# Fused two-layer transformer step: key and row masks, clip and scale, the second norm's place, and K rows on another queue

## Chip, core and metric

The kernel runs on one NeuronCore of a Trainium2 chip, as one program. The metric is the time of one execution on the device, in microseconds (us).

## The reference, cut to what matters

x has 8 batches of 256 tokens with 128 features. Four residual steps follow each other, each on a LayerNorm of x:

```
x = x + L0_xattn(layernorm(x), ctx, ctx)   # 16 heads of 8; blocks of 64 queries see 128 keys in a band; softmax
x = x + L0_ffn(layernorm(x))               # quantised: 128 -> 512, conv of 3 taps, silu, 512 -> 128
x = x + L1_xattn(layernorm(x), ctx, ctx)   # no softmax, so it is folded into one 128x128 matrix per batch
x = x + L1_ffn(layernorm(x))               # 16 experts, top 4 of 2 of 4 groups, and a shared expert
# in L0_xattn, with r the query and c the key of a block:
band  = (c >= r) & (c <= r + 64)
valid = band & ((block > 0) | (c >= 64))
# in L0_ffn, for each token:
scale = 127.0 / clip(max(abs(x)), 1e-05)
```

## The kernel before, in words

Engines are told by these names: TensorE (PE, its weight loads PEld), VectorE (DVE), ScalarE (ACT), POOL (GpSimd), SP (the queue that issues most transfers). Each engine has its own list of instructions, written out by hand, and semaphores (`have`, line 107) tie them together. A batch is 256 tokens, held as two tiles of 128. The program is a software pipeline over the 8 batches. Step t of the loop handles three batches at once: the attention of batch t (stage 1), the FFN, second attention and experts of batch t-1 (stage 2), and the first norm, projections and row maxima of batches t+1 and t+2. There are the setup with a first iteration for batch 0, full iterations t = 1 to 6 (2 to 5 as a loop), t = 7 without a next batch, and t = 8 with stage 2 alone.

**Row units** (`row_unit`, L864). To get each query's maximum, scores are first made with queries on partitions. A unit is one of 8 per batch: k // 4 picks the half t of the tokens, and 4 heads share a bank. L876 writes the mask (identity times `mask_s`, 4 x 96 columns, `start=True`), then 16 small products L882 add the scores. VectorE's `row_max` (L1414) takes the maxima. Units are threaded between the experts' products (`experts`, L1103).

**Key pairs** (`key_pair`, L893). The scores for the softmax are made with keys on partitions. For block n of 4, L901 writes the mask into both banks A[0] and A[1] (identity times `mask_t`, 128 x 512, twice), then L906 adds 8 heads in each bank: heads 0 to 7 from rows 0 to 49 of K and Q, heads 8 to 15 from rows 64 to 113. Both sides hold the numbers as sums of three bfloat16 parts. ScalarE takes the exponentials (L598), `values` (L911) multiplies with V.

**K and Q rows.** ScalarE and POOL split q and k into three bfloat16 parts (`proj` L578, `split_rem` L484 with L487, `split_mid` L588, `split_low` L489 with L491). SP stores each part to DRAM (`keep`, L330) and reads the parts back in another layout (`spread_parts`, L345: six transfers for K by `spread_keys`, six for Q by `spread_queries`). The first row unit of a batch waits for all twelve (`qk_rows`). For batch 0, four of K's transfers are issued by ScalarE (L815), for all others all twelve by SP.

**Norms.** VectorE takes the statistics (`norm_stats`, L1377), POOL makes 1/sqrt (`norm`, L470, the power is L476), VectorE applies (`norm_apply`, L1386, instruction L1389). l1 to l4 are the norms ahead of the four steps. In VectorE's `iteration` (L1741) the second norm's statistics (`ffn_norm`) and its apply stand right ahead of `route` (L1549), the choice of experts. `route` begins when ScalarE has the tanh of the logits (L659). Behind it follow `gate_by_up` (L1624, L1629) and the maxima.

**Second quantisation** (`ffn_quant2`, L1497): maxima of both tiles (L1500), clip (L1503), reciprocal (L1505), `iv2` (L1506), scale (L1510), on 128 x 2 elements each. TensorE spreads the scale with L978, ScalarE copies it (`q2b`), VectorE multiplies (L1516) and rounds (L1522), TensorE multiplies with the second weight (L987), VectorE adds (`add2`, L1531).

**Weighing.** POOL multiplies each expert chunk with its weights (L510, 8 per batch), TensorE adds them up (`down`, L1090, instruction L1098).

## Time and profile before

| what | before |
|---|---|
| median of 3 runs | 414.19 us (412.13 to 414.2) |
| the profiled execution: its own time | 414.31 us |
| its span in the trace | 412.5 us |
| TensorE busy | 355.0 us (86%) |
| VectorE busy | 304.3 us (74%) |
| ScalarE busy | 194.2 us (47%) |
| POOL busy | 116.8 us (28%) |
| chain that ended last | PE 38%, DVE 29%, issue 16%, POOL 6%, ACT 4% |

The busy times are unions of instruction spans. The chain that ended last is followed back from the last instruction, at each step to what released it; its shares say which engine the end depended on. An instruction's span includes the time for which it is held by something that it needs, once it has begun. Where the time of one short matmul is wanted, the distance from start to start is the measure, as matmuls overlap.

### The profile page before, as it was taken

How to read it: one execution, taken by the hardware profiler on the slowest of the kernel's cores; microseconds unless marked ns; L12 is line 12 of the kernel's file. 1: busy time of each engine (PE TensorE's matmuls, PEld its weight loads, DVE VectorE, ACT ScalarE, POOL GpSimd, SP SyncE). 2: the span in 40 equal slices, each digit the busy share in tenths (PEclk: the TensorE clock that was granted, in tenths of full speed). 3: DMA queues.
4: the chain of work that ended last, by engine and by line, in shares of the span. 5: the costliest groups of instructions: out<-in, count | busy, mean ns of one | idle time of the engine just before them, and what ended most of it. 6: DMA issues, size and time to landing. Idle time of an engine off the chain costs nothing.

```text
span 412.5 us, 14320 instructions
## 1 busy us (share of the span) xinstructions
PE 355.0 (86%) x5508; PEld 268.2 (65%) x5508; DVE 304.3 (74%) x1031; ACT 194.2 (47%) x400; POOL 116.8 (28%) x185
## 2 busy tenths in 40 slices
PE   2959988999998899999998999899999988749586
PEld 1826655776766677767776676667676766537466
DVE  6726859878796887778786878687878777697262
ACT  5504513743583357544764357434843564534023
POOL 3501613231522160325123232305121501106205
PEclk9965996999999999999999999999999999988989
DMA  6662153131013100410022001310040000000000
GB/s 200 184 149 74 53 145 136 41 90 40 3 40 104 40 2 21 118 38 0 14 83 58 21 14 46 78 38 0 28 123 1 0 16 3 2 2 0 14 0 13
DMA packets 21850, 20.94 MB, mean 51 GB/s; under 512 B 4408, under 2 KB 19000, under 8 KB 21816
## 3 DMA queue, kind: packets, MB, share of 16 engines
q1 hardware_dynamic: 21112, 18.06, 15.7%
q10 hardware_dynamic: 704, 2.43, 1.9%
q8 instruction: 22, 0.36, 0.4%
q14 instruction: 12, 0.10, 0.1%
HBM read 16.09 MB, written 4.24 MB: 49 GB/s over the span
## 4 chain that ended last, share of the span: by engine, by line
PE 38%; DVE 29%; issue 16%; POOL 6%; ACT 4%; DVEq 2%; DMA 2%; SPq 2%; POOLq 0%; ACTq 0%
PE F L1098 7%; PE A L882 3%; POOL l_rs_s L476 3%; DVE hc L1483 3%; DVE l_xn_s L1389 3%; PE M L1066 2%; PE A L876 2%; DVE hc L1487 2%; PE F L1066 2%; DVE am L1500 2%; PE M L1067 2%; PE F L1067 2%; DVE rden_s L1430 2%; PE A L901 1%; DVEq L1570 1%
## 5 line engine op out<-in xcount | busy, mean ns | idle before, releaser
L510 POOL TENSOR_TENSOR inter<-inter,cbs 128x256 f32<-128x256 f32 x64 | 45.8, 744 | 90.0 <-ACT cbs L673 90.0
L1414 DVE TENSOR_REDUCE mx<-A 128x4 f32<-128x384 f32 x64 | 35.3, 553 | 15.7 <-PE A L882 15.2
L1098 PE MATMUL F<-md_s,inter 128*128 128x128 f32 x288 | 44.4, 283 | 1.4 <-POOL inter L510 1.3
L1098 PEld LDWEIGHTS F<-md_s,inter 128*128 128x128 f32 x288 | 38.1, 191 | 6.4 <-POOL inter L510 4.3
L598 ACT ACTIVATE PT<-A 128x512 f32<-128x512 f32 x64 | 34.5, 591 | 9.8 <-PE A L906 9.8
L666 ACT ACTIVATE ga<-M 128x256 f32<-128x256 f32 x48 | 18.2, 382 | 37.1 <-PE M L1067 37.1
L1389 DVE TENSOR_SCALAR l_xn_s<-x_s,l_mv_s,l_rs_s 128x128 f32<-128x128 f32 x64 | 24.8, 428 | 12.6 <-POOL l_rs_s L476 12.6
L1066 PE MATMUL M<-x4T,mg_s 128*128 128x256 f32 x96 | 32.8, 424 | 1.1 <-DVE inter L1629 1.1
L473 POOL TENSOR_TENSOR l_ve_s<-l_mv_s,eps 128x2 f32<-128x2 f32 x32 | 6.2, 195 | 96.8 <-DVE l_mv_s L1384 96.8
L487 POOL TENSOR_TENSOR rem<-qk,parts_s 128x512 f32<-128x512 f32 x8 | 9.3, 1163 | 82.2 <-ACT qk L584 82.2
L876 PE MATMUL A<-mask_s,identb 128*128 128x384 bf16 x64 | 22.6, 353 | 10.2 <-issue 4.2
L1067 PE MATMUL M<-x4T,mu_s 128*128 128x256 f32 x96 | 29.3, 387 | 0.0
L882 PEld LDWEIGHTS A<-K,Q 48*32 48x32 bf16 x1024 | 13.8, 96 | 17.9 <-issue 17.9
L882 PE MATMUL A<-K,Q 48*32 48x96 bf16 x1024 | 24.0, 216 | 0.0
L476 POOL TENSOR_TENSOR l_rs_s<-l_ve_s,mhalf 128x2 f32<-128x2 f32 x32 | 22.3, 697 | 3.3 <-POOL l_ve_s L473 1.4
L1629 DVE TENSOR_TENSOR inter<-ga,M 128x256 f32<-128x256 f32 x48 | 19.7, 413 | 2.9 <-ACT ga L666 2.8
L1023 PE MATMUL M<-Z_s,Wq_s 128*128 128x128 f32 x128 | 21.7, 290 | 0.0
L901 PE MATMUL A<-mask_t,identb 128*128 128x512 bf16 x64 | 20.1, 392 | 1.1 <-ACT PT L598 0.7
L1067 PEld LDWEIGHTS M<-x4T,mu_s 128*128 128x128 f32 x96 | 19.0, 198 | 2.9
L617 ACT ACTIVATE hc<-hs,columns_s 128x256 f32<-128x256 f32 x32 | 17.3, 591 | 7.5 <-DVE hs L1476 7.5
L1066 PEld LDWEIGHTS M<-x4T,mg_s 128*128 128x128 f32 x96 | 15.9, 199 | 3.9 <-DVE inter L1629 1.8
L1023 PEld LDWEIGHTS M<-Z_s,Wq_s 128*128 128x128 f32 x128 | 18.0, 200 | 0.6
(268 smaller groups left out, 851.0 us busy)
## 6 DMA issues: line engine op xcount, KB each, us to landing
K<-kd SPq DMA_DIRECT2D x44, 80.0 KB, 2.6
Q<-qd SPq DMA_DIRECT2D x48, 64.0 KB, 2.5
qd<-parts_s SPq DMA_DIRECT2D x24, 64.0 KB, 1.5
kd<-parts_s SPq DMA_DIRECT2D x24, 64.0 KB, 1.6
x_s<-in_x SPq DMA_DIRECT2D x8, 128.0 KB, 2.2
ctxT_s<-in_ctxT SPq DMA_DIRECT2D x8, 128.0 KB, 2.1
ctxn<-in_ctx SPq DMA_DIRECT2D x8, 128.0 KB, 2.1
ctx_all<-in_ctxT SPq DMA_DIRECT2D x1, 1024.0 KB, 6.7
```

Of the source, the lines that this page charges most:

```text
L476: pool.tensor_tensor(lrs[p][:, :], lve[p][:, :], mhalf[:, :], ALU.pow).then_inc(sem[p + "_rs"], 1)
L510: pool.tensor_tensor(inter[:, c, :], inter[:, c, :], cbs[:, c % 4, :], ALU.mult)\
L598: nc.scalar.activation(PT[:, n % 2, 8 * (k % 2):8 * (k % 2) + 8, :].rearrange("p h q -> p (h q)"), A[k % 2][:, :], ACT.Exp).then_inc(sem[" ...
L876: pe.matmul(bank[:, 0:HG * KT], identb[:, :], mask_s[:, t:t + 1, :].broadcast_to([P, HG, KT]), start=True, stop=False, skip_group_check=True)
L882: tile = pe.matmul(bank[QT * j:QT * j + QT, KT * h:KT * h + KT], Q[r0:r0 + ROWS, HG * j4 + h, q0:q0 + QT], K[r0:r0 + ROWS, HG * j4 + h, q0 ...
L901: pe.matmul(A[half][:, :], identb[:, :], mask_t[:, min(n, 1):min(n, 1) + 1, :].broadcast_to([P, HH, WIN]), start=True, stop=False, skip_gr ...
L1023: pe.matmul(MB[0][:, 0:P], Wq[:, c, :], Z[:, c, :], start=(c == 0), stop=False)
L1066: pe.matmul(bank[:, 0:S], mg[:, c, :], x4T[:, :], start=True, stop=True)
L1067: pe.matmul(bank[:, S:2 * S], mu[:, c, :], x4T[:, :], start=True, stop=True)\
L1098: last = pe.matmul(Y[:, P * t:P * t + P], inter[:, c, P * t:P * t + P], md[:, c, :], start=(c == 0 and t == 0), stop=(c == MC - 1), skip_g ...
L1389: v.tensor_scalar(xn[p][:, t, :], src[:, t, :], lmv[p][:, t, 0:1], lrs[p][:, t:t + 1], ALU.subtract, ALU.mult).then_inc(sem[p + "_xn"], 1)
L1414: v.tensor_reduce(mx[:, HG * hg:HG * hg + HG, t], A[(k + 1) % 2][:, 0:HG * KT] .rearrange("p (h c) -> p h c", c=KT), AX.X, ALU.max).then_i ...
```

## The change

Five things change.

- `mask_t` becomes [128, 2, 128]: rows 0 to 63 and rows 64 to 127 both hold a mask, queries on rows and keys on columns. In L901's place each bank gets a product with 64 rows: the mask's own half as weights, and the 64 x 64 identity of that half, repeated for 8 heads, as the moving side.
- In row units of the second half of the tokens the mask product writes only columns 0 to 31 and 64 to 95 of each head's 96.
- In `ffn_quant2` the clip and the scale take their constant from a filled tile (`least`, `steps`) by a two-tensor operation.
- In full iterations the second norm is applied behind `front(t + 2)`, the statistics of the batch after the next.
- For batch 1, K's six transfers are issued by ScalarE, between its copies in the first iteration.

```diff
@@ -139,10 +139,11 @@
-        mask_t = sb("mask_t", [P, 2, WIN], BF16)
+        mask_t = sb("mask_t", [P, 2, KEYS], BF16)
+        least, steps = sb("least", [P, T]), sb("steps", [P, T])
@@ -262,9 +263,9 @@
-        FILLS = ["mhalf", "eps", "pad", "ident", "identb", "mask_s", "mask_t", "K_empty", "V", "denom", "ones",
+        FILLS = ["least", "steps", "mhalf", "eps", "pad", "ident", "identb", "mask_s", "mask_t", "K_empty", "V", "denom", "ones",
-        CONSTS = ["ident", "identb"] + ["mask_s"] * 10 + ["mask_t"] * 3 + ["pick"] * PARTS
+        CONSTS = ["ident", "identb"] + ["mask_s"] * 10 + ["mask_t"] * 6 + ["pick"] * PARTS
@@ -342,16 +343,18 @@
                 sp.dma_start(kd[rows, :, WIN:].rearrange("d h s -> (d h) s"), parts[:, part, 1, :])\
                     .then_inc(sem["low_kept" if part == 2 else "qk_kept"], 16)
 
-            def spread_parts(b):
+            def spread_parts(b, keys=True):
                 for part in range(PARTS):
                     keep(b, part)
                 have(sp, "st_ps", b - 1)
                 have(sp, "qk_kept", b)
-                spread_keys(sp, b, 0)
+                if keys:
+                    spread_keys(sp, b, 0)
                 spread_queries(sp, b, 0)
                 have(sp, "low_kept", b)
                 spread_queries(sp, b, 1)
-                spread_keys(sp, b, 1)
+                if keys:
+                    spread_keys(sp, b, 1)
 
             def spread_max(b):
                 have(sp, "max_lo", b)
@@ -402,7 +405,7 @@
             sp.dma_start(bo1[:, :], a["bo1"].partition_broadcast(P)).then_inc(loaded["sums"], 16)
             sp.dma_start(ctx_all[:, :, :], a["ctxT"].rearrange("b p s -> p b s")).then_inc(loaded["sums"], 16)
             spread_max(0)
-            spread_parts(1)
+            spread_parts(1, keys=False)
             load_x(2)
             load_ctxT(2)
             load_ctx(1)
@@ -451,12 +454,15 @@
             def make_key_masks():
 
                 wait_made(pool, s_fill, FILLS, "mask_t")
-                step(pool.affine_select(out=mask_t[:, :, :], in_=mask_t[:, :, :], compare_op=ALU.is_ge, fill=MASKED,
-                                        base=0, pattern=[[0, 2], [-1, WIN]], channel_multiplier=1))
-                step(pool.affine_select(out=mask_t[:, :, :], in_=mask_t[:, :, :], compare_op=ALU.is_ge, fill=MASKED,
-                                        base=WIN, pattern=[[0, 2], [1, WIN]], channel_multiplier=-1))
-                step(pool.affine_select(out=mask_t[:, 0, :], in_=mask_t[:, 0, :], compare_op=ALU.is_ge, fill=MASKED,
-                                        base=-WIN, pattern=[[0, WIN]], channel_multiplier=1))
+                for half in range(2):
+                    m_ = mask_t[HALF * half:HALF * half + WIN, :, :]
+                    step(pool.affine_select(out=m_, in_=m_, compare_op=ALU.is_ge, fill=MASKED, base=0,
+                                            pattern=[[0, 2], [1, KEYS]], channel_multiplier=-1))
+                    step(pool.affine_select(out=m_, in_=m_, compare_op=ALU.is_ge, fill=MASKED, base=WIN,
+                                            pattern=[[0, 2], [-1, KEYS]], channel_multiplier=1))
+                    m_ = mask_t[HALF * half:HALF * half + WIN, 0, :]
+                    step(pool.affine_select(out=m_, in_=m_, compare_op=ALU.is_ge, fill=MASKED, base=-WIN,
+                                            pattern=[[1, KEYS]], channel_multiplier=0))
 
             def make_pick():
 
@@ -825,8 +831,13 @@
             exps(0, 4, 6)
             gram_values(0, 0)
             exps(0, 6, 2 * NB)
-            for k in range(1, 4):
-                gram_values(0, k)
+            gram_values(0, 1)
+            have(act, "qk_kept", 1)
+            spread_keys(act, 1, 0)
+            have(act, "low_kept", 1)
+            spread_keys(act, 1, 1)
+            gram_values(0, 2)
+            gram_values(0, 3)
             sum_row(0)
             sum_row(1)
             iteration(1)
@@ -873,8 +884,14 @@
                     have(pe, "v_sb", b)
                 else:
                     have(pe, "rowmax", b, k - 2)
-                pe.matmul(bank[:, 0:HG * KT], identb[:, :], mask_s[:, t:t + 1, :].broadcast_to([P, HG, KT]),
-                          start=True, stop=False, skip_group_check=True)
+                if t == 0:
+                    pe.matmul(bank[:, 0:HG * KT], identb[:, :], mask_s[:, t:t + 1, :].broadcast_to([P, HG, KT]),
+                              start=True, stop=False, skip_group_check=True)
+                else:
+                    edges = bank[:, 0:HG * KT].rearrange("p (h e c) -> p h e c", e=3, c=QT)[:, :, 0:3:2, :]
+                    at_edge = mask_s[:, t:t + 1, :].rearrange("p t (e c) -> p t e c", c=QT)[:, :, 0:3:2, :]
+                    pe.matmul(edges, identb[:, :], at_edge.broadcast_to([P, HG, 2, QT]),
+                              start=True, stop=False, skip_group_check=True)
                 r0 = HALF * half
                 for h in range(HG):
                     for j in range(P // QT):
@@ -898,7 +915,9 @@
                 for half in range(2):
                     if n:
                         have(pe, "probs", b, 2 * n - 2 + half)
-                    pe.matmul(A[half][:, :], identb[:, :], mask_t[:, min(n, 1):min(n, 1) + 1, :].broadcast_to([P, HH, WIN]),
+                    qs = slice(HALF * half, HALF * half + WIN)
+                    pe.matmul(A[half][:, :], mask_t[qs, min(n, 1), :],
+                              identb[qs, None, qs].broadcast_to([WIN, HH, WIN]),
                               start=True, stop=False, skip_group_check=True)
                 for h in range(HH):
                     for half in range(2):
@@ -1500,14 +1519,14 @@
                     v.tensor_reduce(am2[:, t:t + 1], ffn_banks(b)[t][:, :], AX.X, ALU.max, apply_absolute_value=True)\
                         .then_inc(sem["q2_max"], 1)
                 have(dve, "q2_max", b)
-                v.tensor_scalar(cl2[:, :], am2[:, :], 2 * Q_EPS, None, ALU.max).then_inc(sem["q2_clip"], 1)
+                v.tensor_tensor(cl2[:, :], am2[:, :], least[:, :], ALU.max).then_inc(sem["q2_clip"], 1)
                 have(dve, "q2_clip", b)
                 v.reciprocal(rc2[:, :], cl2[:, :]).then_inc(sem["q2_rec"], 1)
                 v.tensor_scalar(iv2[:, :], cl2[:, :], 0.5 / 127, wmean[:, 1:2], ALU.mult, ALU.mult)\
                     .then_inc(sem["q2_inv"], 1)
                 have(dve, "q2_rec", b)
                 have(dve, "q2b_ps", b - 1)
-                v.tensor_scalar(s2[:, :], rc2[:, :], 127.0, None, ALU.mult).then_inc(sem["q2_s"], 1)
+                v.tensor_tensor(s2[:, :], rc2[:, :], steps[:, :], ALU.mult).then_inc(sem["q2_s"], 1)
 
             def ffn_round2(b):
                 have(dve, "q2b_sb", b)
@@ -1643,6 +1662,8 @@
+                put("least", least[:, :], 2 * Q_EPS)
+                put("steps", steps[:, :], 127.0)
@@ -1773,8 +1794,6 @@
                     norm_apply("l4", x3, t - 1)
                 if stage1:
                     ffn_norm(t)
-                if nxt:
-                    norm_apply("l2", x1, t)
                 if stage1 and not nxt:
                     last_norm_and_route(t - 1, t)
                 elif stage2:
@@ -1785,6 +1804,8 @@
                             row_max(t + 1, c - 1)
                     if nxt2:
                         front(t + 2)
+                    if nxt:
+                        norm_apply("l2", x1, t)
                     for c in range(AHEAD, MC):
                         gate_by_up(t - 1, c)
                         if nxt:
```

Two of the edits change an engine's order. The first is on VectorE, inside the loop. `L1389` is the apply of a norm, `L1381` and `L1384` are statistics, `L1575` is the first operation of `route`, `L1629` is `gate_by_up`. Before, from the fourth norm's apply on:

```order
L1389 TENSOR_SCALAR l_xn_s<-x_s,l_mv_s,l_rs_s 128x128 x2
L1381 BN_STATS l_st_s<-x_s 128x6 x2
L1384 BN_AGGR l_mv_s<-l_st_s 128x2 x2
L1389 TENSOR_SCALAR l_xn_s<-x_s,l_mv_s,l_rs_s 128x128 x2
L1575 SCALAR_TENSOR_TENSOR sc<-lth,gbh 128x32
```

After the change, further down, from the last maxima ahead of `front(t + 2)` on (L1400, L1403 and L1408 are what were L1381, L1384 and L1389; L1433 is `row_max`, L1648 `gate_by_up`):

```order
L1433 TENSOR_REDUCE mx<-A 128x4
L114 ISA
L1400 BN_STATS l_st_s<-x_s 128x6 x2
L1403 BN_AGGR l_mv_s<-l_st_s 128x2 x2
L1408 TENSOR_SCALAR l_xn_s<-x_s,l_mv_s,l_rs_s 128x128 x2
L114 REGISTER_ALU
L1648 TENSOR_TENSOR inter<-ga,F 128x256
```

The second pair of norm rows has left the place ahead of `route` and stands behind the next statistics.

The second is on ScalarE, in the first iteration. `PT` are exponentials, `GK` and `Z_s` copies for the second attention. Before:

```order
L598 ACTIVATE PT<-A 128x512 x2
L642 ACTIVATE GK<-F 128x512
L642 ACTIVATE Z_s<-F 128x512 x2
L755 ACTIVATE usum<-M 128x128
L755 ACTIVATE psum<-M 128x128
```

After:

```order
L604 ACTIVATE PT<-A 128x512 x2
L648 ACTIVATE GK<-F 128x512
L291 DMA K<-kd 16x2560 x6
L648 ACTIVATE Z_s<-F 128x512 x2
L761 ACTIVATE usum<-M 128x128
L761 ACTIVATE psum<-M 128x128
```

The six transfers of K stand between the last `GK` copy and the `Z_s` copies; on SP the four and the two around Q's six are gone.

## Rows read from the trace of the kernel before

**Rows 1.** Windows: length, busy us (count) by engine, PEclk granted, DMA share, GB/s.

```profile
23.40:40.40 17.00, 14.65 (x171) 8.76 (x171) 9.07 (x14) 3.93 (x9) 1.15 (x1) 0.50 0.38 115
...
64.40:71.10 6.70, 6.03 (x55) 4.71 (x56) 5.89 (x16) 2.57 (x7) 3.21 (x4) 0.50 0.19 69
208.00:252.00 44.00, 40.88 (x671) 30.99 (x668) 35.37 (x123) 23.44 (x50) 12.90 (x20) 1.00 0.15 41
```

**Rows 2.** Timeline: start, us, engine, line, operation, count [idle before <-releaser]; setup.

```profile
58.16 0.34 PE L876 MATMUL A<-mask_s,identb 128*128 128x384 bf16 x1 [1.92 <-DMA K<-kd]
...
64.05 0.34 PE L876 MATMUL A<-mask_s,identb 128*128 128x384 bf16 x1 [1.10 <-DVE mx L1414]
...
48.41 2.67 SPq L290 DMA_DIRECT2D K<-kd  x4
...
55.26 0.88 SPq L290 DMA_DIRECT2D K<-kd  x2
...
17.09 1.78 ACTq L290 DMA_DIRECT2D K<-kd  x4
...
49.46 0.60 ACT L642 ACTIVATE GK<-F 128x512 f32<-128x512 f32 x1
```

**Rows 3.** Timeline of PE, one key pair in the loop.

```profile
202.47 0.60 PE L901 MATMUL A<-mask_t,identb 128*128 128x512 bf16 x2
203.00 0.41 PE L906 MATMUL A<-Q,K 50*128 50x64 bf16 x16
203.34 0.71 PE L1023 MATMUL M<-Z_s,Wq_s 128*128 128x128 f32 x4
```

**Rows 4.** Timeline of PE and DVE, from the scale product to `add2`.

```profile
210.35 0.71 PE L978 MATMUL F<-ident,s 128*128 128x128 f32 x4 [0.41 <-DVE s L1510]
...
213.60 0.62 PE L987 MATMUL F<-w2q,int 128*128 128x128 bf16 x8
...
212.87 0.75 DVE L1522 TENSOR_SCALAR int<-th_s 128x512 bf16<-128x512 f32 x2
214.26 0.61 DVE L1531 SCALAR_TENSOR_TENSOR x_s<-F,iv,x1k_s 128x128 f32<-128x128 f32 x2 [0.65 <-PE F L987]
```

**Rows 5.** Timeline of POOL and DVE at the split; last, L1516 in 340:345.

```profile
208.70 1.17 POOL L487 TENSOR_TENSOR rem<-qk,parts_s 128x512 f32<-128x512 f32 x1 [11.65 <-ACT qk L584]
210.64 1.16 POOL L491 TENSOR_TENSOR parts_s<-rem,parts_s 128x512 bf16<-128x512 f32 x1 [0.77 <-ACT parts_s L590]
...
209.07 0.82 DVE L1503 TENSOR_SCALAR cl<-am 128x2 f32<-128x2 f32 x1
...
211.52 0.82 DVE L1516 TENSOR_TENSOR th_s<-hc,q2b 128x512 f32<-128x512 f32 x1
...
340.17 0.17 DVE L1503 TENSOR_SCALAR cl<-am 128x2 f32<-128x2 f32 x1
...
L1516 DVE TENSOR_TENSOR th_s<-hc,q2b x2: 681/682/684, 342.3 to 342.9; 128x512 f32<-128x512 f32 x2
```

(The last row is of the view of one line: count, then ns of one as least/median/most, and first to last start.)

**Rows 6.** Timeline of DVE and ACT at the start of the routing.

```profile
224.10 0.99 DVE L1389 TENSOR_SCALAR l_xn_s<-x_s,l_mv_s,l_rs_s 128x128 f32<-128x128 f32 x2 [1.08 <-POOL l_rs_s L476]
225.02 0.18 DVE L1575 SCALAR_TENSOR_TENSOR sc<-lth,gbh 128x32 f32<-128x32 f32 x1
...
224.48 0.20 ACT L659 ACTIVATE lth<-M 128x32 f32<-128x32 f32 x1
```

**Rows 7.** Timeline of DVE, POOL and PE where the apply comes to stand.

```profile
234.91 0.42 DVE L1629 TENSOR_TENSOR inter<-ga,F 128x256 f32<-128x256 f32 x1 [0.69 <-ACT ga L666]
...
239.93 1.01 DVE L1389 TENSOR_SCALAR l_xn_s<-x_s,l_mv_s,l_rs_s 128x128 f32<-128x128 f32 x2
...
234.18 0.72 POOL L510 TENSOR_TENSOR inter<-inter,cbs 128x256 f32<-128x256 f32 x1 [9.43 <-ACT cbs L673]
...
234.96 0.71 PE L1098 MATMUL F<-md_s,inter 128*128 128x128 f32 x4
```

**Rows 8.** Timeline of POOL, the last select of `mask_t` in the setup.

```profile
16.28 0.24 POOL L458 TENSOR_SCALAR_AFFINE_SELECT mask_t<-mask_t 128x64 bf16<-128x64 bf16 x1
```

## The prediction

> **What bounds the kernel now.** I read the windows first. In one full iteration of the batch loop TensorE is busy 40.88 of 44.00 us, VectorE 35.37, ScalarE 23.44, POOL 12.90 [rows 1]. So TensorE's order is the frame, but time taken from TensorE counts only up to the next wait that ends late. The timeline of one iteration has two kinds of stretch. From the second FFN product L962 to the scale product L978 the convolution, the tanh, ScalarE's queue, POOL's split and VectorE's clip set the pace, and TensorE waits at L971 and L978. From L978 to the end TensorE's own order and the routing chain on VectorE set it. Then I read the setup: TensorE stands still 1.92 us before the first row unit of batch 1, for K rows [rows 2]. All numbers are of the profiled execution (span 412.5 us, its own time 414.31, the median of three runs 414.19), so a sum against 414.31 holds for the median too.
>
> **K rows of batch 1 on ScalarE's queue.** SP issues four K transfers from 48.41 us, then six of Q, then two of K, until 56.14; the last lands at the release of the row unit at 58.16 [rows 2]. Of these 7.7 us the K issues are 2.67 + 0.88 = 3.55. Afterwards SP issues six, and ScalarE six behind its copy L642, which ends at 50.06 [rows 2]. Four K issues on ScalarE's queue took 1.78 us in batch 0 [rows 2], so six take 2.7 and end near 52.8; the slower of the two prices in the rows (2.67 for four) gives 4.0 and 54.1. With the 2.0 us from last issue to release on SP they land between 54.8 and 56.1; TensorE is free at 58.16 - 1.92 = 56.24. I take the whole 1.9 us; the lower end is 0. Queued behind the issues on ScalarE is L642 for Z, which waits for TensorE's L1013 two products later and, if it came half a microsecond late, would hold nobody on the path. Behind SP's queue the next x, context and MoE weights start earlier. The transfers' own price is a separate question: the Trainium skill (DMA: Bandwidth & Descriptors, "Issuing engines are not separate DMA queues") says that transfers of all issuing engines run on the same 16 DMA engines, and that issuing from two saves only the sequencer's time, usually the smaller part. Here issuing is the larger part, 7.7 us against 2.0, so I hold with the row; the other reading is rival B.
>
> **Key masks.** A pair of L901 with 512 columns each begins at 202.47, the first key product at 203.00: 0.53 us [rows 3]. The sixteen L906 with 64 columns take 203.34 - 203.00 = 0.34 us, 21 ns each, less than 64 columns at 2.4 GHz (27 ns): products on the two row halves, in two banks, already run side by side. After the change both masks have that form. The pair then costs one pass of 512 columns (213 ns at 2.4 GHz) fewer: I take 0.22 us, with 0 (no overlap) and 0.53 - 0.22 = 0.31 as ends. In full iterations only the last of four pairs counts, since the first three stand before L971 and L978, whose data come late anyway. Of its 0.22 us, L987 passes on 0.17: its second half needs the integers that L1522 finishes at 213.62, and now starts at about 213.83, 0.23 behind the start 213.60 [rows 4]. VectorE idles 0.65 us for L987 at L1531 [rows 4], so 0.17 goes on. In batch 0 the first pair falls into the stretch at 1.2 GHz [rows 1] but is followed by a wait for ScalarE; I count 0.1 + 2 x 0.22 there. In the last iteration with attention there is no split on POOL, the clip is short, and both last pairs count: 0.45.
>
> **Row masks.** Units of the second half (four per batch) send 256 columns instead of 384: 128/2.4 = 53 ns each. They lie where TensorE runs without a gap, so 4 x 0.053 = 0.21 per full iteration. In batch 0 the clock is 1.2 GHz (granted 0.50 from 23.4 to 40.4 us [rows 1]): 4 x 0.107 = 0.43. In batch 1 VectorE's maxima pace the units; 0.1.
>
> **Clip and scale.** The clip L1503 takes 0.82 us on two elements, and 0.17 in the iteration in which POOL has no split [rows 5]. POOL's L487 ends at 209.87, the clip at 209.89: it is held while POOL works, and runs in the last 0.17. Does a two-tensor operation escape? L1516 is one, with both inputs in SBUF. Its first starts at 211.52 under POOL's L491 (until 211.80) and takes 0.82, where it takes 0.68 without POOL [rows 5]: execution began at 211.66, 0.14 before POOL's end, just as the clip's began at 209.72, 0.15 before POOL's. The new clip reads two SBUF tiles too. I take 0 for both operations; the other end is rival A. The Trainium skill has a sentence for each side: SBUF — State Buffer, "Who interferes with whom", lets two SBUF inputs contend with a GpSimd instruction that reads SBUF; Advanced Engine Details and Errata, "Mode Summary", names only two-port instructions, and the new operation is none.
>
> **Second norm behind the next statistics.** Now VectorE waits 1.08 us for POOL, applies the second norm in 0.99, and starts routing at 225.02, though the tanh of the logits is there at 224.68 [rows 6]. Without the apply, routing starts at 224.72: 0.30 us earlier, and everything behind the routing with it, since TensorE waits for its first maxima and then for its last weights. The apply lands where VectorE idles 0.69 us before L1629, which waits for ScalarE [rows 7]. There POOL's weighing begins (234.18), 0.03 us after VectorE would start the apply. Two such operations under the weighing took 1.01 us at 239.93 [rows 7], so L1629 comes about 0.2 late; later idle time absorbs it. The price is on POOL: if its first product loses the port to the first apply, it ends about 0.15 late, while TensorE wants it only 0.05 after its end (234.96 against 234.91) [rows 7]. I charge 0.15 per iteration; ends 0 and 0.45 (three products so delayed).
>
> **Setup fills.** Two more fills of two elements, and six selects instead of three on POOL. The third now starts at 16.28 and takes 0.24 [rows 8]; three more at up to 0.5 us end near 18.5, and the masks are first used after 23.4 us, when batch 0's rows have landed. Nothing; without that cover, 1.5 us once.
>
> **Sum.** Setup: 0.43 + 0.1 + 0.44 + 1.9 + 0.1 = 3.0. Six full iterations: 6 x (0.17 + 0.21 + 0.30 - 0.15) = 3.2. Last: 0.45. Together 6.6; 414.3 - 6.6 gives 407.7, I say **407.6 us**.
>
> **The rivals.**
> A. The two-tensor clip is not held. Then the clip ends at 209.24, but `iv2`, still a tensor-scalar operation, is held in its place until about 209.93, so the scale is ready only 0.27 earlier; if L1516 is free too, 0.41 more comes to the integers, and L987 gains 0.5 instead of 0.17: 6 x 0.33 = 2.0, 405.6 us. Against it: L1516 at 0.82. Chance 0.07.
> B. The K rows don't land sooner, because the two queues share what moves them: the 1.9 stays, 409.5 us. For it: SP's Q issues show a stall (4.10 us for six) that no issue cost explains. Chance 0.14.
> C. The masks don't overlap: 0.54 + 6 x 0.17 + 0.45 = 2.0 are lost, 409.6. Against it: 21 ns per L906. Chance 0.08.
> D. The moved norm and POOL's weighing block each other at each of three products: 0.45 instead of 0.15, 6 x 0.3 = 1.8 lost, 409.4. For it: two applies under the weighing took 1.01 us [rows 7]. Against it: two operations can delay two products at most, if each gets the port once. Chance 0.10.
> BCD. Two of B, C, D at once: 411.3 to 411.5; all three, 413.3. Chance 0.05.
> E. Slower: TensorE's granted clock. It was 0.50 (1.2 GHz) from 64.4 to 71.1 us, right behind a wait of 1.10 us for maxima [rows 2], though TensorE was then busy 6.03 of 6.70; in the loop it is 1.00 [rows 1]. The change makes TensorE's work shorter and its waits at L971 and L978 longer, by 0.7 us per iteration, so a fall there is conceivable. A stretch of 6.7 us at half clock costs at most 3.35. From two such stretches (6.7) the gain is gone; with three, 417.7. For it: only that waits grow; against it: 3.1 us of waits in every iteration (44.00 - 40.88) do not bring it down now. Chance 0.05.
> The forecast keeps 0.51.
>
> **Numbers.** About 0.5%, 2.1 us, can be told from no change. Faster than 412.1: forecast, A, B, C, D and most of the double cases, 0.88. Within: 0.07. Slower: E, 0.05. The range takes in A to D with the bounds of their terms: below 405.6 another 0.9 if POOL is not delayed and about as much if the half-clock stretch at 64 us goes, 403.8; above 409.6 a partly open K wait beside one other miss, 411.5.
>
> **What would show it.** Right: no wait for K before the first row unit of batch 1; pairs of key masks starting a few ns apart and 0.3 us to the first key product; the masks of second-half units 0.05 shorter; the clip still 0.8 us; routing starting with the tanh's end; the apply at about 234 taking near 1 us; an iteration of 43.3 instead of 43.8 us. Wrong: a clip of 0.17 (A), the wait for K still there (B), masks 0.22 apart (C), TensorE waiting for POOL at each L1098 (D), a new stretch with PEclk at half (E).

## The result, and the profile after

Before ran 414.19 us in the median of 7 executions (412.13 to 415.1), the changed kernel 410.0 (407.93 to 411.26): ratio 0.988 with the interval 0.986 to 0.991, 4.2 us less. The profiled execution took 410.43 us with a span of 408.7. In a later series the changed kernel took 409.2 against 414.38 (ratio 0.988, interval 0.984 to 0.992). The forecast was 407.6 in 403.8 to 411.5. Ratios leave out executions more than 1.5% above the fastest of their kernel (a slower state, 440.98 us in the worst of the new kernels); medians are of all executions.

Where the 3.8 us between the two spans are is read from four marks: the first maximum over the hidden values of the first FFN (`am2`, on VectorE once per batch), the first row maximum of batch 0, and the ends.

| stretch | before, us | after, us | difference | forecast |
|---|---|---|---|---|
| start to `am2` of batch 0 (setup) | 75.81 | 75.73 | -0.1 | -3.0 |
| six full iterations | 263.03 | 258.94 | -4.1 | -3.2 |
| `am2` of batch 6 to that of 7 | 30.93 | 30.62 | -0.3 | -0.45 |
| the rest | 42.72 | 43.42 | +0.7 | 0 |

So the loop gave more than forecast, and the setup gave nothing. The windows view of the changed kernel (columns as in [rows 1]) shows why the setup did not in this execution:

```profile
23.40:40.40 17.00, 14.47 (x187) 9.30 (x187) 9.45 (x16) 4.35 (x10) 1.15 (x1) 0.50 0.38 115
40.40:47.40 7.00, 6.17 (x105) 4.54 (x106) 6.90 (x7) 3.25 (x8) 6.41 (x5) 0.51 0.14 41
...
205.58:248.71 43.13, 39.94 (x669) 30.88 (x668) 35.79 (x123) 23.34 (x49) 12.86 (x20) 1.00 0.15 42
```

The granted clock is 0.50 (1.2 GHz) from 23.4 to 47.3 us, where before it was back at 1.00 (2.4 GHz) by 40.4. The third row is a full iteration: 43.13 us, with TensorE busy 39.94; before, 43.8 by the same mark (two iterations from 207.75 to 295.34 us).

The timeline of the setup (start, us, queue or engine, line):

```profile
49.70 3.86 SPq L280 DMA_DIRECT2D Q<-qd  x6
...
50.77 3.04 ACTq L291 DMA_DIRECT2D K<-kd  x6
...
58.16 0.34 PE L888 MATMUL A<-mask_s,identb 128*128 128x384 bf16 x1 [0.24 <-DMA K<-kd]
```

The issues are over at 53.80, not at 56.14 as in [rows 2], yet the row unit starts at 58.16 as before: the last transfer landed at 58.12, before at 58.11. TensorE's wait fell from 1.92 to 0.24 because TensorE came later.

The timeline of one key pair and of a second-half row mask in the loop, against [rows 3]:

```profile
200.31 0.39 PE L919 MATMUL A<-identb,mask_t 64*128 64x512 bf16 x2
200.54 0.40 PE L925 MATMUL A<-Q,K 50*128 50x64 bf16 x16
...
233.00 0.27 PE L893 MATMUL A<-mask_s,identb 128*128 128x256 bf16 x1
```

Two masks take 0.39 us together, and the first key product comes 0.23 us behind them; it was 0.53. The clip and POOL, against [rows 5]:

```profile
206.91 0.82 DVE L1522 TENSOR_TENSOR cl<-am,least 128x2 f32<-128x2 f32 x1
...
206.54 1.17 POOL L493 TENSOR_TENSOR rem<-qk,parts_s 128x512 f32<-128x512 f32 x1 [10.96 <-ACT qk L590]
```

The two-tensor clip still takes 0.82 us and ends with POOL's operation (207.71 and 207.73). The routing and the moved apply, against [rows 6, 7]:

```profile
222.04 0.20 ACT L665 ACTIVATE lth<-M 128x32 f32<-128x32 f32 x1
...
222.27 0.19 DVE L1594 SCALAR_TENSOR_TENSOR sc<-lth,gbh 128x32 f32<-128x32 f32 x1 [1.68 <-ACT lth L665]
...
231.40 1.54 DVE L1408 TENSOR_SCALAR l_xn_s<-x_s,l_mv_s,l_rs_s 128x128 f32<-128x128 f32 x2
231.45 2.10 POOL L516 TENSOR_TENSOR inter<-inter,cbs 128x256 f32<-128x256 f32 x3 [9.13 <-ACT cbs L679]
...
232.23 0.71 PE L1117 MATMUL F<-md_s,inter 128*128 128x128 f32 x4
```

VectorE now stands idle 1.68 us and starts routing as soon as the tanh ends. The apply takes 1.54 us for two where 1.0 was expected, while POOL's three products take 2.10, 0.70 each, as before. So VectorE is the one that is held, and TensorE's L1117 follows 0.06 us behind the first product.

### The profile page after: what moved, and what is told of

Read it like the earlier page. It is cut to its first block, busy times and chain, and to the rows that moved or that the text cites. A ratio compares the mean times of both kernels' runs of the same rounds, so it can differ in the third digit from the quotient of the medians.

```text
span 408.7 us, 14328 instructions
## 1 busy us (share of the span) xinstructions
PE 352.3 (86%) x5508; PEld 271.3 (66%) x5508; DVE 307.9 (75%) x1033; ACT 194.8 (48%) x400; POOL 117.9 (29%) x188
## 4 chain that ended last, share of the span: by engine, by line
PE 42%; DVE 32%; issue 11%; ACT 5%; DVEq 3%; DMA 3%; POOL 2%; ACTq 0%; SPq 0%; POOLq 0%
PE F L1117 7%; DVE hc L1502 3%; PE A L899 3%; DVE hc L1506 3%; PE M L1085 2%; PE F L1085 2%; PE M L1086 2%; DVE am L1519 2%; DVE l_xn_s L1408 2%; PE F L1086 2%; PE M L944 2%; PE F L1027 2%; PE F L1032 2%; DVE hs L1495 1%; DVEq L1589 1%
## 5 line engine op out<-in xcount | busy, mean ns | idle before, releaser
L1117 PE MATMUL F<-md_s,inter 128*128 128x128 f32 x288 | 44.6, 284 | 1.3 <-POOL inter L516 1.3
L1433 DVE TENSOR_REDUCE mx<-A 128x4 f32<-128x384 f32 x64 | 35.0, 550 | 11.7 <-PE A L899 11.7
L1117 PEld LDWEIGHTS F<-md_s,inter 128*128 128x128 f32 x288 | 38.4, 192 | 6.7 <-POOL inter L516 4.7
L672 ACT ACTIVATE ga<-M 128x256 f32<-128x256 f32 x48 | 18.2, 382 | 35.5 <-PE M L1086 35.5
L1085 PE MATMUL M<-x4T,mg_s 128*128 128x256 f32 x96 | 32.8, 424 | 1.1 <-DVE inter L1648 1.1
L1408 DVE TENSOR_SCALAR l_xn_s<-x_s,l_mv_s,l_rs_s 128x128 f32<-128x128 f32 x64 | 25.9, 446 | 6.2 <-POOL l_rs_s L482 6.1
L1648 DVE TENSOR_TENSOR inter<-ga,M 128x256 f32<-128x256 f32 x48 | 19.7, 413 | 3.2 <-ACT ga L672 3.2
L1085 PEld LDWEIGHTS M<-x4T,mg_s 128*128 128x128 f32 x96 | 15.9, 199 | 3.9 <-DVE inter L1648 1.8
L672 ACT ACTIVATE ga<-F 128x256 f32<-128x256 f32 x24 | 9.2, 385 | 17.5 <-PE F L1086 17.0
L1032 PE MATMUL F<-BV,GK 128*64 128x128 f32 x256 | 17.5, 279 | 0.0
```

What stands on the lines that cost most here:

```text
L672: nc.scalar.activation(ga[:, c % RING, :], R[c % RING][:, 0:S], ACT.Silu).then_inc(sem["g_silu"], 1)
L1032: last = pe.matmul(bank[D1 * odd:D1 * odd + D1, P * i:P * i + P], GK[:, D1 * h:D1 * h + D1], BV[:, h, :], start=True, stop=True, skip_grou ...
L1085: pe.matmul(bank[:, 0:S], mg[:, c, :], x4T[:, :], start=True, stop=True)
L1117: last = pe.matmul(Y[:, P * t:P * t + P], inter[:, c, P * t:P * t + P], md[:, c, :], start=(c == 0 and t == 0), stop=(c == MC - 1), skip_g ...
L1408: v.tensor_scalar(xn[p][:, t, :], src[:, t, :], lmv[p][:, t, 0:1], lrs[p][:, t:t + 1], ALU.subtract, ALU.mult).then_inc(sem[p + "_xn"], 1)
L1433: v.tensor_reduce(mx[:, HG * hg:HG * hg + HG, t], A[(k + 1) % 2][:, 0:HG * KT] .rearrange("p (h c) -> p h c", c=KT), AX.X, ALU.max).then_i ...
```

## The experiments

Eleven runs of ten kernels were made, in three series, each on one chip beside the kernel before. "At 0.50" below is the time in which an execution had the lower clock: twice (1 - mean granted clock) times the span.

**The parts one at a time.** Each of the first four is the kernel before with one part of the change and nothing else.

Key masks alone:

```diff
-pe.matmul(A[half][:, :], identb[:, :], mask_t[:, min(n, 1):min(n, 1) + 1, :].broadcast_to([P, HH, WIN]),
+qs = slice(HALF * half, HALF * half + WIN)
+pe.matmul(A[half][:, :], mask_t[qs, min(n, 1), :], identb[qs, None, qs].broadcast_to([WIN, HH, WIN]),
```

> The kernel before with the narrow key masks alone. Theory: in the loop the pair of masks starts a few ns apart and stands 0.22 to 0.24 us ahead of the first key product instead of 0.53; a full iteration is 0.17 to 0.3 us shorter, the last one with attention 0.44, together 1.5 to 2.2 us. In the setup the shorter masks give 0.5 us by themselves, but if they are what kept the granted clock at 0.50 until 47.28 us in the changed kernel, the stretch at half clock ends there here too, not at 40.44, key pair 3 of batch 0 comes 1 us later than before, and the gain is about 0.5 to 1 us, ratio near 0.998. Rival 1: the clock has nothing to do with the key masks; the stretch ends at 40.44 us as before, and the ratio is 0.994 to 0.995. Rival 2: the end of the stretch differs from execution to execution of one kernel; then it can be found at either place here, and the spread of the times is as wide as that of the changed kernel (over 3 us).

Measured: 414.4 us in the median, ratio 0.9985 (0.996 to 1.001). The iteration is 43.62 us by the `am2` marks, 0.17 less than before's 43.79: the very size forecast for an iteration. The whole time is not clearly less. The twelve executions were at 0.50 for 43.7 us in the mean, those of before beside them for 39.1. Within the twelve the time goes with this: 410.63 us with 31 us at 0.50, 415.25 with 51.

Row masks alone:

```diff
-pe.matmul(bank[:, 0:HG * KT], identb[:, :], mask_s[:, t:t + 1, :].broadcast_to([P, HG, KT]),
...
+    edges = bank[:, 0:HG * KT].rearrange("p (h e c) -> p h e c", e=3, c=QT)[:, :, 0:3:2, :]
...
+    pe.matmul(edges, identb[:, :], at_edge.broadcast_to([P, HG, 2, QT]),
```

> The kernel before with the narrow row masks alone. Theory: 0.05 us for each of four masks, 0.2 us per full iteration, 6 x 0.2 = 1.2 us, in batch 0 another 0.4; in batch 1 nothing that is not absorbed by the wait for K rows (1.9 us). Ratio 0.996 to 0.997. The granted clock: if it is the row masks that lengthened the first stretch at half clock (23.4 to 47.28 us in the changed kernel, to 40.44 before), it ends at 47.28 here, and the 0.4 turns into a loss of about 1 us, which the K wait hides. Rival: the maxima on VectorE pace the units in the loop also, then an iteration keeps 43.8 us and the ratio is 1.000.

Measured: 413.01 us, ratio 0.997 (0.995 to 0.999). The iteration is 43.65, 0.14 less; forecast was 0.21. (The profiled execution was this kernel's longest, 417.95 us, but its clock was at 1.00 throughout the loop, where this is read.)

The apply alone, moved as in the change:

```diff
-                if nxt:
-                    norm_apply("l2", x1, t)
...
                     if nxt2:
                         front(t + 2)
+                    if nxt:
+                        norm_apply("l2", x1, t)
```

> The kernel before with the second norm's apply alone moved. Theory: routing starts 0.30 us earlier and TensorE loses nothing at the weighing, since VectorE and not POOL is held where the two meet (1.5 us for two applies in the changed kernel): 6 x 0.30 = 1.8 us, iteration 43.5, ratio 0.9957. Rival, as the prediction charged it: POOL's first product is 0.15 later and TensorE waits for it, 6 x 0.15 = 0.9 us, iteration 43.65, ratio 0.998. Rival: what routing gains is lost at the next wait for VectorE, ratio 1.000.

Measured: 413.62 us, ratio 0.998 (0.995 to 1.001), at 0.50 for 40.4 us. The iteration is 43.50, 0.29 less: the whole 0.30 without the charge of 0.15. The timeline shows who gives way:

```profile
233.73 1.54 DVE L1389 TENSOR_SCALAR l_xn_s<-x_s,l_mv_s,l_rs_s 128x128 f32<-128x128 f32 x2
...
233.78 1.41 POOL L510 TENSOR_TENSOR inter<-inter,cbs 128x256 f32<-128x256 f32 x2 [9.13 <-ACT cbs L673]
...
234.55 0.71 PE L1098 MATMUL F<-md_s,inter 128*128 128x128 f32 x4
```

K rows alone on ScalarE's queue:

```diff
-            spread_parts(1)
+            spread_parts(1, keys=False)
...
+            spread_keys(act, 1, 0)
+            spread_keys(act, 1, 1)
```

> The kernel before with K rows of batch 1 alone on ScalarE's queue. The setup's clock is as before (half until 40.44 us). Theory: the twelve transfers take 8.4 us from the first issue to the last landing, as in the changed kernel, against 9.7 before; first issue at 48.4, last landing at 56.8, TensorE waits about 0.5 us instead of 1.92, gain 1.4 us, ratio 0.9966. Rival 1, as predicted: everything has landed when TensorE comes at 56.24, no wait, gain 1.9 us, ratio 0.9954. Rival 2: nothing lands sooner when the cores' transfers are not delayed by a late start, wait still near 1.9 us, ratio 1.000. Rival 3: the wait goes, but what follows (maxima of batch 1, first iteration) absorbs it, and the first maxima of the FFN's second quantisation stand at 75.8 us as before.

Measured: 413.94 us, ratio 0.9975 (0.995 to 1.000). The timeline of its setup:

```profile
47.74 3.15 SPq L279 DMA_DIRECT2D Q<-qd  x6
48.80 2.87 ACTq L290 DMA_DIRECT2D K<-kd  x6
...
56.94 0.34 PE L883 MATMUL A<-mask_s,identb 128*128 128x384 bf16 x1 [1.47 <-DMA K<-kd]
```

The issues end at 51.67 us, 4.5 earlier than the 56.14 of before, and TensorE still waits 1.47 us: the last transfer lands at 56.90, 5.2 us behind the last issue. Each transfer takes longer than before. The view of the transfers (count, KB each, median us from issue to landing) and a window with the columns of [rows 1], first of before, then of this kernel:

```profile
K<-kd SPq DMA_DIRECT2D x6, 80.0 KB, 2.5
Q<-qd SPq DMA_DIRECT2D x6, 64.0 KB, 2.4
...
50.00:52.00 2.00, 1.94 (x103) 1.81 (x93) 0.58 (x1) 0.06 (x1) 0.00 (x0) 1.00 0.45 123
```

```profile
K<-kd ACTq DMA_DIRECT2D x6, 80.0 KB, 5.2
Q<-qd SPq DMA_DIRECT2D x6, 64.0 KB, 3.7
...
50.00:52.00 2.00, 2.00 (x64) 1.79 (x55) 1.22 (x3) 0.00 (x0) 0.00 (x0) 1.00 1.11 183
```

The DMA share, the column before the last, is the time that packets took over that of the 16 engines; above 1, packets overlap.

Counted from the first row maximum of batch 0, `am2` of batch 0 comes at 49.13 instead of 49.76 us: 0.63 gained of the 1.9 forecast. Not all of this need be the transfers': in this execution the first stretch at 0.50 lasts 13.6 us, in before's 17.0. From the first issue to the last landing it is 9.16 us instead of 9.70.

**The changed kernel again, and two rivals on it.** The same kernel once more:

> The changed kernel again, unchanged, as the measure for the three kernels beside it, on the same chip. Expected: 409.5 to 410.5 us, ratio 0.988 to 0.990. Over its executions, the time spent at the granted clock of 0.50 (worked out from the mean granted clock and the span of each) should explain most of the spread: the first four experiments gave 0.2 to 0.3 us of time for each us more at 0.50.

Measured: 409.2 us (408.12 to 411.83), ratio 0.988 (0.984 to 0.992). In this profiled execution the first stretch at 0.50 ends at 40.01 us, and the second is from 63.90 to 70.73, as in before. So here the two setups can be compared at one clock:

```profile
46.95 3.46 SPq L280 DMA_DIRECT2D Q<-qd  x6
48.01 3.09 ACTq L291 DMA_DIRECT2D K<-kd  x6
...
56.60 0.34 PE L888 MATMUL A<-mask_s,identb 128*128 128x384 bf16 x1 [1.36 <-DMA K<-kd]
```

From the first row maximum of batch 0 (25.77; before 26.05) TensorE is free for the row unit after 29.47 us instead of 30.19, and `am2` comes after 48.40 instead of 49.76: the setup gains 1.36 us. The wait for K is 1.36, not 0. The twelve transfers take 9.60 us from the first issue to the last landing, only 0.1 less than before.

The mask product of batch 0's key pairs sent twice:

```diff
+for i in range(2 if isinstance(b, int) and b == 0 else 1):
     pe.matmul(A[half][:, :], mask_t[qs, min(n, 1), :],
               identb[qs, None, qs].broadcast_to([WIN, HH, WIN]),
```

> The changed kernel with the mask product of each key pair sent twice in batch 0 (the second overwrites the first with the same numbers), so that TensorE is as busy there as with the wide masks. Theory: the narrow key masks lengthen the time at 0.50 in the setup; the kernel before with the key masks alone spent 43.7 us at 0.50 in the mean of its executions, the kernel before 39.1, which at 0.2 to 0.3 us of time per us is 1 us of the 1.7 that the masks should have gained. Here the mean time at 0.50 is then 3 to 5 us less than that of the changed kernel, and the time the same or up to 0.7 us less, though there is 0.5 us more work. Rival: the time at 0.50 is the same as the changed kernel's and the time 0 to 0.5 us longer; then the 4.6 us had another cause.

Measured: 409.71 us, ratio 0.989 (0.985 to 0.993), at 0.50 for 35.5 us in the mean of six, against 39.2 in thirteen executions of the changed kernel. The time is no less. And those thirteen stand where 56 executions of before stand, 39.0. That narrow masks lengthen the time at 0.50 is therefore not shown, and the 43.7 of the key masks alone stays unexplained.

A clip that has one input, and no scale operation:

```diff
-v.tensor_tensor(cl2[:, :], am2[:, :], least[:, :], ALU.max)
+v.tensor_reduce(cl2[:, :], am2[:, :, :], AX.X, ALU.max)
...
-v.tensor_tensor(s2[:, :], rc2[:, :], steps[:, :], ALU.mult)
...
-nc.scalar.activation(q2b[:, :], ffn_banks(b)[0][:, 0:S], ACT.Copy)
+nc.scalar.activation(q2b[:, :], ffn_banks(b)[0][:, 0:S], ACT.Copy, scale=127.0)
```

> The changed kernel with a clip that POOL should not hold: the constant stands in the second column of each maximum's tile, and the clip is a reduction by maximum over the two columns, with one input. The factor 127 of the scale moves into ScalarE's copy of the spread scale, so that the scale operation goes away. Theory of the hold: the clip takes about 0.17 us instead of 0.82 and the scale product on TensorE can start about 0.9 us earlier (1.25 us from the last maximum to the scale now, 0.35 then). Of this little arrives: the next operation with two inputs in SBUF (multiply by the scale) now meets POOL's second split operation from its start and is held by that, so the integers come at most 0.1 us earlier, iteration 43.0 to 43.1 us. Rival 1: the multiply begins before POOL's second operation and holds POOL instead; the whole 0.5 to 0.9 us arrives at the second FFN product, iteration 42.5, 3 us less. Rival 2: the reduction is held too (0.8 us) and only the scale operation's 0.16 is gained.

Measured: 410.8 us, ratio 0.988 (0.983 to 0.993); the iteration is 43.19 us, 0.07 more than the changed kernel's. The timeline of VectorE, POOL and ScalarE there:

```profile
207.13 0.16 DVE L1522 TENSOR_REDUCE cl<-am 128x2 f32<-128x4 f32 x1
...
209.07 1.93 DVE L1533 TENSOR_TENSOR th_s<-hc,q2b 128x512 f32<-128x512 f32 x2
...
208.68 1.17 POOL L497 TENSOR_TENSOR parts_s<-rem,parts_s 128x512 bf16<-128x512 f32 x1 [0.74 <-ACT parts_s L596]
...
207.98 0.63 ACT L596 ACTIVATE parts_s<-rem 128x512 bf16<-128x512 f32 x1
208.51 0.37 ACT L636 ACTIVATE q2b<-F 128x256 f32<-128x256 f32 x1
```

The clip takes 0.16 us, and in all eight batches: it is not held. The scale product on TensorE starts 0.63 us behind the last maximum instead of 1.31. Then the gain goes in two steps. ScalarE has its split copy L596 ahead of the scale's copy, and the multiply L1533 starts 1.97 us behind the last maximum instead of 2.47. There it meets POOL's second split operation (until 209.85) and takes 1.33 us instead of 0.81 for its first half, which ends 3.30 us behind the last maximum; in the changed kernel it is 3.28. The hold has moved from the clip to the multiply.

**The clock.** 30 products of constants on TensorE, into a half bank that is not used yet, where it stands still before batch 0's first row unit:

```diff
+for i in range(30):
+    pe.matmul(O[:, 1, :], identb[:, :], identb[:, None, :].broadcast_to([P, T, P]), start=True, stop=True)
 for k in range(4):
     row_unit(0, k)
```

> The changed kernel with 30 products of 256 columns of constants, into a half bank that nothing uses yet, placed where TensorE stands still for 4.04 us before the first row unit of batch 0 (21.06 to 25.10 us). They leave no result that is read. Theory: the first stretch at 0.50 begins because TensorE did little from 20 to 23.4 us (busy 1.06 of 3.40), and it costs time because TensorE's work from 27 to 34 us has no gap. With the fillers the clock stays at 1.00 there, the eight row units of batch 0 take less than the 0.87 us each of the changed kernel, the first maximum over the FFN's hidden values stands 2 to 4 us earlier than 75.7, and the kernel is 2 to 4 us shorter than the changed one: 406 to 408. Rival 1: what stands between 25 and 47 us is paced by VectorE, ScalarE and POOL, and the clock matters little: within 0.7 us of the changed kernel. Rival 2: the clock falls all the same, some microseconds later, because the work in the setup is too thin anyhow; then the fillers move the stretch and the gain is under 1 us. Rival 3: if it is already at 0.50 when they run, they take 6.4 us and delay the first row unit by 2 us.

Measured: 405.9 us, ratio 0.980 (0.976 to 0.984), 3.3 us less than the changed kernel beside it. The row of the page with the clock in 40 slices, first of the changed kernel, then of this one:

```profile
PEclk9965696999999999999999999999999999968889
```

```profile
PEclk9999998999999999999999999999999999978989
```

and the timeline of TensorE in this one:

```profile
20.78 3.44 PE L1366 MATMUL O<-identb 128*128 128x256 bf16 x30
25.18 0.34 PE L888 MATMUL A<-mask_s,identb 128*128 128x384 bf16 x1 [0.96 <-DMA K<-kd]
25.44 0.35 PE L899 MATMUL A<-K,Q 48*32 48x96 bf16 x16
25.73 0.34 PE L888 MATMUL A<-mask_s,identb 128*128 128x384 bf16 x1
```

With the fillers the stretch at 0.50 that began at 23.4 us is gone; a row unit takes 0.55 us instead of 0.87, and `am2` of batch 0 stands at 68.88, 5.3 us ahead of the execution with the stretch until 40.0. The six executions still differ, from 402.35 us with 14 us at 0.50 to 408.21 with 37.

The same kernel again, as the measure for the last two:

> The changed kernel with the 30 fillers ahead of batch 0's row units, once more, as the measure for the two kernels beside it. Expected: 403 to 407 us and again a ratio near 0.980, with no stretch at 0.50 before 57 us in the profiled execution.

Measured: 404.58 us, ratio 0.976 (0.972 to 0.981).

More fillers of the same kind, where TensorE stands still in the tail and in batch 1's row units:

```diff
                 gate_up(b, 4)
+                keep_busy(34)
                 ffn_turn(n)
...
+                    if not stage1:
+                        keep_busy(24)
                     route(t - 1)
...
+                keep_busy(8)
                 row_unit(1, 6)
                 row_unit(1, 7)
+                keep_busy(8)
                 max_rows(1)
```

> The same with the same kind of filler at four more places where TensorE stands still: 34 ahead of the FFN's turn in the last attention iteration (wait of 4.05 us), 24 ahead of the last turn for the routing (3.00 us), 8 ahead of row unit 6 of batch 1 and 8 ahead of its turn of maxima (waits of 1.21 and 1.04 us). Theory: each stretch at 0.50 begins behind such a wait (59.4, 356.4 and 380.3 us in the profile of the kernel with the first fillers alone), so the three go away, 13.6 us at 0.50 fewer, at 0.2 to 0.3 us each 2.7 to 4 us; some of it comes back where a filler delays its successor; 1.5 to 3.5 us less than the kernel with the first fillers. Rival 1: in the tail VectorE sets the pace, and the clock changes nothing: within 0.7 us. Rival 2: the 16 fillers in batch 1 hold up the row units, and the first maximum of the second quantisation comes 1 us later.

Measured: 401.85 us (400.77 to 407.7), ratio 0.970 (0.965 to 0.974), 3% less than before. The median is 2.7 us below that of the kernel beside it, but this step is not clear of the noise: over the executions that the ratios count the medians are 401.55 and 403.49 us and the means differ by 1.8 with a standard error of 1.1, and the two profiled executions by 0.7 (401.17 and 401.84). At 0.50 the six were 10.5 us in the mean, the six beside them 22.4. `am2` of batch 0 is where it was (68.39 and 68.38), so the 16 fillers in batch 1 delay nobody. The timeline of TensorE in the tail, of the kernel with the first fillers and then of this one:

```profile
354.97 1.09 PE L990 MATMUL A<-ident,hc 128*128 128x128 f32 x8 [4.05 <-DVE hc L1515]
357.55 0.45 PE L1093 MATMUL M<-identb,cparts 128*96 128x128 bf16 x2 [1.49 <-DVE cparts L1642]
357.79 1.17 PE L1085 MATMUL F<-x4T,mg_s 128*128 128x256 f32 x2
...
387.94 0.31 PE L1093 MATMUL M<-identb,cparts 128*96 128x128 bf16 x2 [1.74 <-DVE cparts L1642]
```

```profile
355.14 1.09 PE L990 MATMUL A<-ident,hc 128*128 128x128 f32 x8 [0.34 <-DVE hc L1525]
357.71 0.31 PE L1093 MATMUL M<-identb,cparts 128*96 128x128 bf16 x2 [1.49 <-DVE cparts L1652]
357.86 0.65 PE L1085 MATMUL F<-x4T,mg_s 128*128 128x256 f32 x2
...
386.34 0.31 PE L1093 MATMUL M<-identb,cparts 128*96 128x128 bf16 x2 [2.02 <-DVE cparts L1652]
```

The two products that wait for VectorE at 355 and 357.7 come no sooner; what follows them runs at twice the clock (L1085 0.65 us for two instead of 1.17). Behind the wait of 1.49 us the clock falls all the same, from 359.8 to 363.2, half as long. The stretch in batch 1's row units (59.1 to 62.5 us) is gone. So is the one from 380.0 to 383.4, and the last product that waits for `cparts` comes 1.6 us sooner; but behind its wait of 2.02 us a new stretch runs from 387.1 to 390.5. From `am2` of batch 7 to the end the kernel takes 41.8 us instead of 42.7.

K rows back on SP's queue, with the first fillers:

```diff
-            spread_parts(1, keys=False)
+            spread_parts(1)
```

> The changed kernel with the first fillers, and K rows of batch 1 back on SP's queue, so that the transfers' part of the change is alone undone while the clock in the setup is at 1.00 throughout. Theory (the transfers' own pace decides, rival B of the prediction): the twelve take 9.6 to 9.7 us from first issue to last landing on one queue, 8.9 on two (42.34 to 51.26), so TensorE's wait before the first row unit of batch 1 grows from 1.23 to about 1.9 us, and the kernel is 0.5 to 0.8 us longer. Rival (issuing decides, as predicted): the wait grows by the 3.5 us of K issues on SP less what is covered, to 3 us or more, and the kernel is 2 us longer or more. Rival: nothing changes.

Measured: 404.86 us, ratio 0.975 (0.971 to 0.979), 0.3 more than beside it, less than can be told. The clock was not at 1.00 throughout in the profiled execution (0.50 from 36.3 to 43.1 and from 56.7 to 67.0 us), so only the transfers are read:

```profile
44.98 2.52 SPq L291 DMA_DIRECT2D K<-kd  x4
47.55 4.19 SPq L280 DMA_DIRECT2D Q<-qd  x6
51.78 0.89 SPq L291 DMA_DIRECT2D K<-kd  x2
...
54.72 0.34 PE L884 MATMUL A<-mask_s,identb 128*128 128x384 bf16 x1 [1.83 <-DMA K<-kd]
```

9.69 us from first issue to last landing, and the wait back at 1.83; with the K rows on ScalarE's queue and the same fillers it was 8.92 and 1.23. All profiles together: on one queue 9.70, 9.50, 9.80, 9.61 and 9.69 us (before, key masks, row masks, apply, and this one), on two 8.41, 9.60, 8.98, 8.43, 9.16, 8.92, 8.45 and 8.66. The means are 9.66 and 8.83: two queues save 0.8 us.

## Why the prediction held where it did, and where it did not

The time fell, by 4.2 us in one series and 5.2 in the other, where 6.6 was forecast. One term of the sum carries most of the shortfall.

- **K rows, the step that failed.** "I take the whole 1.9 us" was too much: alone it gave 0.63 us at `am2` and 0.54 from the first issue to the last landing, and with the rest of the change TensorE waits 1.36 us in the execution at before's clock. The prediction took the 2.0 us behind the last issue as fixed. When the issues ended 4.5 us earlier, the time from last issue to last landing grew from 2.0 to 5.2 us. In before, on one queue, a transfer lands some 2.5 us behind its issue and the DMA share is 0.45 or less while they run (48 to 56 us), which fits the issues setting the pace there, as the prediction read. On two queues they come closer together, a transfer takes 3.7 to 5.2 us, the share reaches 1.11, and the transfers set the pace themselves. In the mean of all profiles two queues save 0.8 us. This is rival B but for that part. Two things stay open: why the same twelve take anything from 8.4 to 9.6 us on two queues, and why two of the twelve issues on SP take 1.3 and 1.8 us where the others take 0.4. The Trainium skill (DMA: Bandwidth & Descriptors, "Issuing engines are not separate DMA queues") says that the transfers of all issuing engines run on the same 16 DMA engines and interleave; the trace agrees, with the share of 1.11 where it was 0.45.
- **Masks in the setup.** 0.97 us was forecast from the narrower masks before the first row unit of batch 1; at the same clock TensorE is there 0.72 sooner. It counts since the batch's transfers start sooner as well (21.18 us behind the first row maximum instead of 22.36). With the K rows the setup gains 1.36 us of the 3.0, and in this profile nearly all of it is the earlier start, as the transfers took 9.60 us against 9.70.
- **Key masks in the loop.** 0.17 per iteration forecast, 0.17 measured alone. The pair itself saves 0.30 (0.53 to 0.23), its upper end.
- **Row masks in the loop.** 0.21 forecast, 0.14 measured; the products still start side by side with their neighbours, and what is not seen is why a third of it is lost.
- **The apply.** 0.30 forecast and measured (0.29 alone); the charge of 0.15 for POOL did not come. The reason given for it, that POOL loses the port to the apply, had the loser wrong: VectorE is held (1.54 us for two, where 1.01 was taken as the price) and POOL is not (0.70 per product). That also is why rival D did not happen.
- **Together.** 0.17 + 0.14 + 0.29 = 0.60 by the parts, 0.67 in the changed kernel (43.79 to 43.12), against 0.53 forecast. Over six iterations 4.1 us against 3.2. From `am2` of batch 6 to that of batch 7 it is 0.31, against 0.45.
- **Clip and scale.** Zero, as forecast, and for the reason given: two SBUF inputs are held under POOL as the tensor-scalar form was, 0.82 us in both; from the last maximum to the scale product it is 1.31 us in both. The Trainium skill (SBUF — State Buffer, "Who interferes with whom") lets two SBUF inputs contend, and the trace agrees with that; a reduction with one input took 0.16 at the same place. The two operations have no run of their own. Rival A priced the free clip at 2.0 us. The experiment shows that its premise would not have been enough: a free clip gains nothing, since ScalarE's queue and then the hold of the multiply take the gain back.
- **The clock, rival E.** It is not a loss of the change: 39.2 us at 0.50 in thirteen executions of the changed kernel, 39.0 in 56 of before. But its spread is as large as the effects that were to be measured. Over these 69 executions, one us more at 0.50 goes with 0.20 to 0.22 us more time (fitted within each kernel), and one kernel is at 0.50 for anything from 31 to 47 us (before, up to 55). The profiled execution of the changed kernel was the one with the most, 47 us. That goes with what it lacks: its setup took 1.3 us more than that of the other profile (49.66 against 48.40 us from the first row maximum to `am2`), and its tail 0.7 more than before's, while two kernels with the same change and less time at 0.50 (mask product sent twice, first fillers) have a tail of 42.7 us like before's.

The sum with the measured terms is 1.4 + 4.1 + 0.3 = 5.8 us for equal clocks; the means of all executions, 414.6 (56) and 409.7 (13), differ by 4.9. About 1 us is not accounted for. Of the 4.1, 0.4 us stand in one wait of TensorE in the iteration behind `am2` of batch 1 (1.09 us at 127 us in before, 0.72 in the changed kernel, 0.17 in its second profile) for which the profile names no releaser and which no part of the change was meant to touch. The ratios of the four parts add up to 3.7 us, against the 4.2 and 5.2 of the whole, each of them good to about 1 us. One sum of the prediction does not come out: the forecast and rivals A to D alone have chances of 0.90, so "faster" could not be 0.88.

## What to carry to other kernels

When the trace shows a stretch at half clock and TensorE is busy without a gap in it, look at the wait that stands ahead of it: 30 harmless products in a wait of 4 us were worth 3.3 us here, and with all fillers the ratio to before went from 0.988 to 0.970, more than the whole change had brought. Before a transfer's issue is moved to another queue, do not take the time behind the last issue as fixed: closer issues can make each transfer slower, so look at the DMA share while they run and at the time from issue to landing. And when an operation is freed from a hold, look at what next meets the same neighbour.

## What the runs showed of the hardware

- The granted clock was at 1.00 in the whole loop, in every profile, with waits of some 3 us in every iteration; it fell to 0.50 in or behind single longer ones, 4.04 us in the setup, 4.05 and 3.00 in the tail, but also behind two of only 1.21 and 1.04 us in batch 1's row units. What parts these from the waits in the loop is not shown. Work without a result in such a wait took the setup's first stretch away in four profiles (in one of them another came, from 36.3 to 43.1 us), and halved the first one in the tail; the second one there was replaced by another 7 us later.
- Executions of one kernel in one series differ in how long they run at 0.50 (34 to 44 us in six of the changed kernel). The first stretch of the changed kernel ended at 47.3 us in one profile and at 40.0 in another.
- Where a VectorE operation with two SBUF inputs or in tensor-scalar form and a POOL operation overlap, the one that comes second waits in the clip (0.82 us instead of 0.16) and the multiply (1.33 instead of 0.68), but in the apply at 231.40 us VectorE had begun 0.05 us before POOL and was the one held, 1.54 us for two, with POOL's three at 0.70 each.
- Twelve transfers of 64 and 80 KB, read back from DRAM, took 9.66 us in the mean from one queue and 8.83 from two, though the issues ended 4.5 us earlier where that was changed alone; there the median time from issue to landing grew from 2.5 to 5.2 us for K's.
- Products with 64 rows on the two halves, in two banks, start 3 ns apart: two of 512 columns take 0.39 us, as [rows 3] had suggested with smaller ones.
